# Closing pairs of tiles at once in the second half, and moving the first weighing and the dinv products

## The edit

Pairs from number 7 on (tiles 14 and up) are closed at once instead of from number 10 on. The first half of z is taken by VectorE after tile 16 and weighted by TensorE behind tile 15; the third part of the core's own rows is added behind tile 16. The four products of `adjT` and `dinv_row` for the direct tiles go from GpSimd to VectorE, one behind each of tiles 17 to 20. For the direct tiles, the zero-degree guard is no multiply between reciprocal and root any more, but two factors (`kept`) that go into the Newton step.

```diff
--- before.py
+++ after.py
@@ -36,7 +36,7 @@
 OPEN_AT = 4
 RING = 6
 BUFS = 8
-LAGGING = 9
+LAGGING = 6
 ACT_COLS = 2176
 LAST_PARTS = [(0, 2048), (2048, 3328), (3328, 4096)]
 DIRECT_ACT_COLS = 1536
@@ -47,10 +47,11 @@
 SCALE_OWN_AT = 6
 DINV_ROW_AT = 9
 SPREAD_AFTER = 3
-OWN_ADDS_AFTER = (4, 6, 17, 18)
+OWN_ADDS_AFTER = (4, 6, 16, 18)
 TURN_AFTER = 4
-TAKE_FIRST_AT = 20
-WEIGH_FIRST_AFTER = 18
+TAKE_FIRST_AT = 16
+WEIGH_FIRST_AFTER = 15
+SCALE_COLUMNS_AT = 17
 POOL_BLOCKS = 2
 EPS = 1e-5
 SLOPE = 0.01
@@ -117,6 +118,7 @@
         root = sb("root", [P, OTHERS])
         square = sb("square", [P, OTHERS])
         c = sb("c", [P, OTHERS])
+        kept = sb("kept", [P, 2])
         deg_row = sb("deg_row", [1, OWN])
         own_in = sb("own_in", [P, OWN_TILES, 2])
         own_inv = sb("own_inv", [P, OWN_TILES, 2])
@@ -255,11 +257,6 @@
                             out=slots[:, t % RING, C + a:C + b], out_offset=None, in_=last_parts[n][:, :],
                             in_offset=at, bounds_check=P - 1, oob_is_err=False).then_inc(got_last[n], 16)
 
-            pool.wait_ge(dinv_row_ready, 1)
-            for t in DIRECT:
-                nc.gpsimd.tensor_tensor(adjT[:, t, :], adjT[:, t, :], dinv_row[:],
-                                        ALU.mult).then_inc(columns_scaled, 1)
-
             for b in range(POOL_BLOCKS):
                 pool.wait_ge(y_leaky, b + 1)
                 nc.gpsimd.tensor_tensor(y_sb[:, b, :], y_sb[:, b, :], xs[:, b, :], ALU.add).then_inc(y_ready_pool, 1)
@@ -446,14 +443,31 @@
                 dve.wait_ge(got[t % RING], arrived(t))
                 sum_columns(t, DIRECT_ACT_COLS, N, t)
 
-            def invert_direct(n):
-                take_degrees(DIRECT[n], DIRECT[n] + 1)
+            def add_direct_sums(t):
+                one = slice(t, t + 1)
+                dve.wait_ge(act_summed, t + 1)
+                dve.wait_ge(dve_step, steps[0])
+                step(nc.vector.scalar_tensor_tensor(out=degree[:, one], in0=sum_dve[:, one], scalar=1.0,
+                                                    in1=sum_act[:, one], op0=ALU.add, op1=ALU.add))
+
+            def invert_direct(t):
+                one = slice(t, t + 1)
+                step(nc.vector.scalar_tensor_tensor(out=product[:, one], in0=degree[:, one], scalar=FLOOR,
+                                                    in1=spread[:, one], op0=ALU.max, op1=ALU.mult))
+                nc.vector.reciprocal(inverse[:, one], product[:, one]).then_inc(inverse_ready, 1)
+                mark(nc.vector.tensor_scalar(kept[:, 0:1], degree[:, one], FLOOR, 1.5, ALU.is_gt, ALU.mult))
+                mark(nc.vector.tensor_scalar(kept[:, 1:2], degree[:, one], FLOOR, -0.5, ALU.is_gt, ALU.mult))
 
             def scale_direct(n):
                 t = DIRECT[n]
-                step(make_scales(PAIRS + n + 1, t, t + 1))
+                one = slice(t, t + 1)
+                dve.wait_ge(rooted, PAIRS + n + 1)
+                step(nc.vector.tensor_scalar(square[:, one], root[:, one], root[:, one], product[:, one], ALU.mult,
+                                             ALU.mult))
+                step(nc.vector.tensor_scalar(square[:, one], square[:, one], kept[:, 1:2], kept[:, 0:1], ALU.mult,
+                                             ALU.add))
                 dve.wait_ge(weighed_copied, n + 1)
-                nc.vector.tensor_scalar(direct[:, n, :], direct[:, n, :], c[:, t:t + 1], None,
+                nc.vector.tensor_scalar(direct[:, n, :], direct[:, n, :], square[:, one], root[:, one], ALU.mult,
                                         ALU.mult).then_inc(direct_ready, 1)
 
             def sum_last(n):
@@ -465,13 +479,9 @@
                 s = slice(LAST, LAST + 1)
                 dve.wait_ge(act_summed, LAST + n + 1)
                 dve.wait_ge(dve_step, steps[0])
-                if n == 0:
-                    step(nc.vector.scalar_tensor_tensor(out=degree[:, s], in0=sum_dve[:, s], scalar=1.0,
-                                                        in1=sum_act[:, s], op0=ALU.add, op1=ALU.add))
-                else:
-                    step(nc.vector.scalar_tensor_tensor(out=degree[:, s], in0=sum_dve[:, LAST + n:LAST + n + 1],
-                                                        scalar=degree[:, s], in1=sum_act[:, LAST + n:LAST + n + 1],
-                                                        op0=ALU.add, op1=ALU.add))
+                step(nc.vector.scalar_tensor_tensor(out=degree[:, s], in0=sum_dve[:, LAST + n:LAST + n + 1],
+                                                    scalar=degree[:, s], in1=sum_act[:, LAST + n:LAST + n + 1],
+                                                    op0=ALU.add, op1=ALU.add))
 
             def add_self_loops():
                 dve.wait_ge(own_columns_in, 16)
@@ -525,6 +535,12 @@
                         dve.wait_ge(second_made, k + 1)
                     nc.vector.tensor_tensor(z_sb[:, k], z_ps[:, half, k], dinv_row[:],
                                             ALU.mult).then_inc(z_ready[half], 1)
+
+            def scale_columns(t):
+                dve.wait_ge(dinv_row_ready, 1)
+                dve.wait_ge(colsum_made, 1)
+                nc.vector.tensor_tensor(adjT[:, t, :], adjT[:, t, :], dinv_row[:],
+                                        ALU.mult).then_inc(columns_scaled, 1)
 
             norm_own()
             dve.wait_ge(consts_ready, 1)
@@ -554,24 +570,27 @@
                     scale_own()
                 if t == TAKE_FIRST_AT:
                     take_z(0)
-
-            sum_direct(DIRECT[0])
-            invert_direct(0)
-            scale_direct(0)
-            take_z(1)
-            sum_direct(DIRECT[1])
-            invert_direct(1)
-            scale_direct(1)
+                if 0 <= t - SCALE_COLUMNS_AT < len(DIRECT):
+                    scale_columns(DIRECT[t - SCALE_COLUMNS_AT])
+
+            for n in range(2):
+                sum_direct(DIRECT[n])
+                add_direct_sums(DIRECT[n])
+                invert_direct(DIRECT[n])
+                scale_direct(n)
+                if n == 0:
+                    take_z(1)
             sum_direct(DIRECT[2])
-            invert_direct(2)
+            add_direct_sums(DIRECT[2])
+            invert_direct(DIRECT[2])
             sum_last(0)
             scale_direct(2)
-            add_last_sums(0)
+            add_direct_sums(LAST)
             sum_last(1)
             add_last_sums(1)
             sum_last(2)
             add_last_sums(2)
-            invert_degrees(slice(LAST, LAST + 1))
+            invert_direct(LAST)
             scale_direct(3)
 
             for b in range(OWN_TILES):
```

## The program it belongs to

```python
h = relu(layernorm(x))                        # x: 4096 x 256, no weights, eps 1e-5
A = adj + eye(4096)                           # adj: 4096 x 4096, entries 0 or 1
deg = A.sum(axis=1)
dinv = where(deg > 0, rsqrt(deg), 0)
A = A * dinv[:, None] * dinv[None, :]
R, D = h[:2048] @ weightr, h[2048:] @ weightd # 256 x 256 each
out = x + leaky_relu(A @ concat([R, D]) + bias, 0.01)
```

## Where the time went without the edit

| | us |
|---|---|
| median of 3 runs | 166.12 (165.76 to 166.5) |
| the profiled execution's own time | 166.01 |
| its span, slowest core (core 0) | 164.2 |
| spans of the cores | 158.7 to 164.2 |
| busy: TensorE, VectorE, ScalarE, GpSimd | 113.3, 119.1, 85.7, 49.7 |

### One profiled run, no edit

The page is one execution under the profiler, slowest core; times in us unless marked ns, Lnnn a source line. Parts: engine busy times, 40 slices in busy tenths (PEclk is TensorE's granted clock), DMA queues, the critical chain, the costliest instruction groups (busy, mean ns, idle before and its releaser), DMA issues.

```text
span 164.2 us, 1265 instructions; the slowest of 8 cores (158.7 to 164.2 us)
## 1 busy us (share of the span) xinstructions
PE 113.3 (69%) x290; PEld 49.7 (30%) x290; DVE 119.1 (73%) x355; ACT 85.7 (52%) x120; POOL 49.7 (30%) x49
## 2 busy tenths in 40 slices
PE   0005999999604089667998099809289999999540
PEld 0000112112004034133454046404034455468330
DVE  0899889963757889997856656566497996268863
ACT  8992000003167799378875768576466436406330
POOL 8991002740213224062242023124025930000021
PEclk9999999999995558999999858996969999999996
DMA  5999999999999999989999999999999995200003
GB/s 178 243 283 331 333 333 341 325 327 349 335 348 314 344 339 297 352 318 324 320 299 301 352 335 327 348 339 317 336 331 346 316 322 218 89 28 0 0 0 128
DMA packets 6281, 45.43 MB, mean 277 GB/s; under 512 B 2268, under 2 KB 2525, under 8 KB 3224
## 3 DMA queue, kind: packets, MB, share of 16 engines
q0 software_dynamic: 4256, 34.87, 63.2%
q1 hardware_dynamic: 2018, 10.49, 20.3%
HBM read 71.83 MB, written 0.52 MB: 441 GB/s over the span
## 4 chain that ended last, share of the span: by engine, by line
DMA 53%; PE 16%; DVE 13%; issue 5%; ACT 5%; POOL 3%; SPq 2%; POOLq 0%; DVEq 0%
DMA slots<-table,fetch 40%; DMA adjT<-columns 13%; PE z_ps L599 10%; DVE slots L380 4%; ACT slots L277 4%; POOL slots L245 3%; PE z_ps L621 2%; SPq L207 1%; PE z_ps L625 1%; PE y_ps L625 1%; DVE own_rows L580 1%; DVE own_rows L584 1%; PE y_ps L632 1%; PE z_ps L632 1%; DVE own_rows L514 1%
## 5 line engine op out<-in xcount | busy, mean ns | idle before, releaser
L277 ACT ACTIVATE slots<-slots 128x2176 f32<-128x2176 f32 (+4 forms) x30 | 54.6, 1821 | 54.8 <-DMA slots<-table,fetch 54.8
L599 PE MATMUL z_ps<-adjT,g 128*128 128x512 f32 x96 | 51.2, 681 | 21.2 <-ACT g L298 21.2
L245 POOL DMA_INDIRECT slots<-table,fetch x24 | 24.8, 1031 | 70.3 <-ACT slots L277 44.5
L590 PE MATMUL deg_ps<-adjT,ones 128*1 128x512 f32 x64 | 29.7, 626 | 14.0 <-DMA adjT<-columns 14.0
L599 PEld LDWEIGHTS z_ps<-adjT,g 128*128 128x128 f32 x96 | 20.0, 218 | 46.8 <-ACT g L298 26.3
L380 DVE SCALAR_TENSOR_TENSOR slots<-slots 128x960 f32<-128x960 f32 (+4 forms) x30 | 33.6, 1121 | 0.1
L394 DVE BATCH_NORM_STATS2 stats<-slots 128x6 f32<-128x256 f32 x24 | 10.2, 425 | 20.9 <-DMA slots<-table,fetch 20.9
L371 DVE TENSOR_REDUCE most<-adjT 128x4 f32<-128x2048 f32 x7 | 16.0, 2280 | 1.2 <-DMA adjT<-columns 1.2
L590 PEld LDWEIGHTS deg_ps<-adjT,ones 128*1 128x1 f32 x64 | 5.5, 87 | 37.3 <-issue 37.3
L386 DVE TENSOR_SCALAR g<-slots,meanvar 128x256 f32<-128x256 f32 x24 | 14.0, 583 | 0.9
L298 ACT ACTIVATE g<-g,c 128x256 f32<-128x256 f32 x24 | 10.7, 494 | 1.9 <-DVE c L422 1.9
(11 more groups left out here) (75 smaller groups left out, 113.8 us busy)
## 6 DMA issues: line engine op xcount, KB each, us to landing
adjT<-columns SPq DMA_DIRECT2D x7, 1024.0 KB, 18.7
adjT<-own_columns SPq DMA_DIRECT2D x1, 1024.0 KB, 9.2
xs<-x_own SPq DMA_DIRECT2D x1, 512.0 KB, 3.7
direct<-x_direct SPq DMA_DIRECT2D x1, 512.0 KB, 5.9
w_sb<-weights SPq DMA_DIRECT2D x1, 512.0 KB
slots<-table,fetch POOLq DMA_INDIRECT x24, 19.5
out<-own_rows SPq DMA_DIRECT2D x1, 256.0 KB, 2.3
out<-own_rows SPq DMA_DIRECT2D x2, 128.0 KB, 2.1
```

The costliest lines, as they stand in the source:

```text
L245: nc.gpsimd.indirect_dma_start(out=slots[:, t % RING, :], out_offset=None, in_=table[:, :], in_offset=at, bounds_check=DIRECT[0] * P - 1, ...
L277: nc.scalar.activation(cols, cols, ACT.Copy, accum_out=sum_act[:, at:at + 1]).then_inc(act_summed, 1)
L590: ins = pe.matmul(colsum_ps, ones[:, 0:1], adjT[:, t, :], start=(first and t == t0), stop=(last and t == t1 - 1))
L599: ins = pe.matmul(z_ps[:, half, k, :], g[:, t % BUFS, k * P:(k + 1) * P], adjT[:, t, :], start=first, stop=last)
```

## On the chip

Change in run time: -3.5%.

The changed kernel took 161.14 us (median of 4 runs, 159.94 to 162.63) beside 165.98 us for the kernel before: a ratio of 0.9647, 95% interval 0.9593 to 0.970. Timed again later, it took 158.97 us beside 164.01 us, 0.9681 (0.9624 to 0.9738). The profiled execution took 161.41 us; its slowest core is now core 2, with a span of 159.6 us (before: core 0, 164.2 us).

A forecast was written before the change was run, and what follows sets the result against it. The prediction took TensorE's gapless chain before the second z as the bound after the transfers. 166.1 less 4 us for earlier z and 1 us for the guard gave 161.1; it predicted 160.8 us, range 158.4 to 163.4.

The forecast's parts named there:

- one emptied queue: TensorE before the second z: earlier pair adds and first weighing empty its gapless work, z taken at 142.1 instead of 146.1, 4 us gained.
- predicted at about 102 us: First weighing of z on TensorE: moved to about 102 us, where TensorE has time.
- the last pair and not the queue would set z: Second z: tile 23, summed by 132.9, sets it once TensorE's queue is emptied; z made at 140.5.
- predicted near 135.1: TensorE's start on the last pair: tile 23 summed by 132.9, then about 2.2 us for closing with the first scaling.
- the price at a low clock: TensorE's 8 passes for the last pair, after idling: 5.4 us, not 3.4; a full clock would give 159 in all.
- 1.6 us until VectorE has taken z: Hand-over of the second z from TensorE to VectorE: made at 140.5, taken by 142.1.
- off the chain: GpSimd's four products, 4.95 us: not on the chain of waits, though VectorE's rectifying is stretched to 5.87 us beside them.
- fall into its waits for data: The four products moved to VectorE: 4 times 0.65 us, absorbed while VectorE waits for data.
- VectorE's undisturbed pace: Closing of tile 23 before TensorE's last passes: about 2.2 us with the first scaling, from its sum at 132.9.
- the folded guard: Closings of direct tiles behind z: one 0.17 us step fewer before and after the root, some 0.3 us each for three, 1 us.
- The way to no gain that did not come: Closing pairs at once frees slots later, some 1.4 us for each of five pairs; fully passed on, 168 us; slower 0.04.
- the transfers fade out by about 145 us: End of the transfers: over by about 145 us, last part wanted at about 149.5, so they should not bind.

## Afterwards

### Why the prediction was right, and where it was not

**The main cause.** Before the change, the end of this kernel hangs on the second z, and z came late because TensorE worked off a queue: from 119.6 to 145.5 us it had no gap, and its last 20 passes (8.6 us) began at 136.9, when the last pair was already being scaled (from 136.8). The change shortened that queue and moved z from 144.74 to 140.61 us on the slowest cores; the span went from 164.2 to 159.6. In a second trace of the changed kernel z came at 138.63 and the span was 157.6. With both scheduling moves put back (pairs closed late, first z weighed late) and the rest of the change kept, the kernel took 164.02 us beside 164.28 for the kernel before: nothing was left of the gain. Moving GpSimd's products away was needed as well, so that VectorE could close the last pair in time.

**Two moves, one gain.** The prediction put both down as one emptied queue, and so they are: each takes roughly 7 us out of the late queue (the first weighing is 6.74 us; earlier closing takes out tiles 16 and 17, 5.4 us at the low clock, and the third part of the core's own rows, 1.7 us). With the weighing alone put back the kernel took 158.95 us (0.974 of the kernel before on that chip), with the closing alone put back 159.29 us (0.9734), and the full change 158.97 us on another chip (0.9681). One of the two is enough; what a second adds, if anything, is inside the intervals of about 1.5 us. With the closing late TensorE still has no gap before z, but its queue then ends hardly later than the last pair's own closing and its passes at the low clock would: from tile 23's start to z it is 9.3 us there, and 9.4 and 8.8 us in two traces of the full change. The first weighing was predicted at about 102 us and came at 110.5; that was early enough.

**What sets z now.** That the last pair and not the queue would set z was right. Taken one by one, the terms missed a little and cancelled. Tile 23 came at 131.23, 0.4 us later than on the slowest core before, and TensorE started at 135.55 (predicted near 135.1). It took 5.78 us for 8 passes (predicted 5.4, the price at a low clock, because it would have idled), so they ended at 141.3 and not at 140.5. The prediction then allowed 1.6 us until VectorE has taken z; but VectorE takes the first half while TensorE still works, and was done 0.7 us behind the last pass, as it had been before the change (145.5 to 146.2). So z was taken by 142.06 (predicted 142.1), and an agreement this close is luck: with 0.7 us for that step the prediction's own terms would have given 160.2 us in all. The granted clock shows 6 and 5 tenths there: after 5.13 us without work TensorE ran at its lower level of 1.2 GHz for part of the passes. The Trainium skill (TensorE: Matmul & The Clock Gate, What's actually happening) describes an array that falls to 1.2 GHz when idle and returns to 2.4 GHz under load; the trace agrees, with 5.78 us for 8 passes after the wait against 20 in 8.75 us without one. The low-clock price does not follow every wait: with the first weighing alone put back, TensorE on core 5 waited 3.63 us and still did its last 8 passes in 3.70 us.

**The products: a part of the gain that the prediction did not name.** It said that GpSimd's four products were off the chain and that on VectorE they would fall into its waits for data. The second half held: they cost 0.69 us each there, between 111 and 121 us, and the data rate did not drop. But it priced the last closing at VectorE's undisturbed pace without saying that the move of the products is what grants that pace. With the products back on GpSimd and the rest of the change kept, the kernel took 162.56 us (0.9911 of the kernel before instead of 0.9681, which is 3.8 us): they start behind the last fetch, just when tile 23 comes, and VectorE's sum of it took 5.32 us instead of 1.14. From tile 23 to its scaling it was 7.86 us instead of 3.76. Before the change this stall hid behind TensorE's queue. So the gain of 5 us needs both: the shorter queue without the moved products gives about 1.5 us, with an interval (0.9813 to 1.0008) that reaches no gain at all, and the moved products without the shorter queue give none.

**The guard: mis-sized.** The prediction gave the folded guard 1 us, 0.3 us for each of three closings behind z. With the old guard alone put back, the kernel took 158.93 us against 158.97: no difference. In the traces a closing is 1.66 us with the fold and 1.75 without: 0.1 us, because the fused steps with two per-partition operands are longer (0.27 against 0.16 us). The step that failed was to count steps and their hand-overs at the old duration. Of the 4.6 us between the two slowest spans, 4.1 are z, 0.1 the way from z to the last degree, 0.1 the last closing, and 0.3 the tail behind it (7.08 against 6.80 us), of which the time from the last output issue to the end is nearly all (2.4 against 2.1 us). The sum came out at 161.1 and the median at 161.14 although the guard's term was too large by 0.8 us: z and the tail made up 0.4 of it, and 0.3 is only the distance of the median from the profiled execution (161.41). The agreement to a tenth is luck, that to a microsecond is not.

**The way to no gain that did not come, and the bound that is near.** The prediction feared that closing pairs at once would free slots later. Taking z early did make VectorE stand 4.54 us before the first z and delayed a fetch (GpSimd waited 5.76 us for the slot), but the transfers already under way covered most of it: 339 GB/s from 103 to 119 us. The prediction also let the transfers fade out by about 145 us and the last part not bind. They still moved 92 GB/s from 144 to 148 us, and in the changed kernel ScalarE waits for a part of the last tile on seven of the eight cores, on five of them for its very last part, by 0.2 us. On the slowest core it waited 0.62 and 0.16 us for the first two parts, and the chain of waits ends in the last fetch; before, ScalarE of the slowest core waited for no part. What an earlier z could still bring that core is an estimate from its trace: the root for the third direct tile stands behind ScalarE's sum of the last tile's first part and starts at 147.53, VectorE takes it up at 148.26, and elsewhere it does so 0.23 us after a root starts. That leaves about 0.5 us. It was not tried.

### What to carry to other kernels

When an engine is at the end of a chain with a queue of work, take the queue's length against the arrival of its last input: whatever move shortens it to that point gives the gain, and a second one that does the same adds little or nothing. Before trusting the new path, look at what was stretched in the shadow of the old one (an instruction at 5.87 us instead of 0.35) and ask which engine ran beside it; here that stall would have become the next bound. Where one engine takes up a result while the other still makes its second half, read the overlap from a row of the kernel before and do not add the two times. Fusing tiny steps saves only what the fused instruction does not give back, so price it by an instruction with the same operands.

### What the runs showed of the hardware that was not expected

GpSimd's elementwise products do not slow VectorE a little, they hold it: on every core of the kernel before, one VectorE instruction lasted until all four were over (5.87 us instead of 0.35 with one input tensor; 5.32 instead of 1.14 with two, when the products were put back), not only until the next of them ended at 1.27 us each. The one with one input had even begun 0.76 us before the first product (127.23 against 127.99), while GpSimd issued its last fetch. Why it was not done in its 0.35 us the traces do not show; on core 6 of the same kernel that instruction took 0.36 us beside such an issue. The batch statistics begun 0.3 us into the products took their usual 0.43 us. The Trainium skill (SBUF — State Buffer, Terms) has the two engines share one pair of ports under an exclusive lock held for a full instruction; that VectorE was fully blocked agrees, while the hold here spans four instructions issued back to back.
